# Norm statistics of the next batch in the last two groups of the turn before: FFN attention of a macaron block, one core

### What is the reference?

```python
def _forward(hs, ...):                       # hs = _layernorm(x), B, S = 8, 512; H = 16, KPH = 8
    Q = (hs @ q_w + q_b)...; K = (hs @ k_w + k_b)...; V = (hs @ v_w + v_b)...
    scores = einsum('bhsk,bhtk->bhst', Q[..., :KPH], K) / sqrt(KPH)
    ao = einsum('bhst,bhtv->bhsv', softmax(scores, axis=-1), V)
    mla_out = concatenate([ao, zeros]) @ o_w + o_b
    probs = softmax(mla_out @ router_w + router_b);  topw, topi = top_k(probs, 2)
    ... experts (gelu FFN) weighted by topw ...
    return hs + 0.3 * moe_out
x = x + 0.5 * ffn(_layernorm(x));  x = x + attn(_layernorm(x));  x = x + 0.5 * ffn(_layernorm(x))
```

### What was edited?

The statistics and the aggregation of batch f+1 move from groups 0 and 1 of its own turn to groups 14 and 15 of turn f, for f+1 = 2 to 7 (counted from START). Batches 0 and 1 keep the old place (`EARLY`). `refine` and `normalise` stay in groups 2 and 3. ACT's `root` moves from group 1 to group 0 for the batches whose statistics were moved. No instruction is added or dropped.

```diff
-            FRONT = {1: root, 5: evacuate_hsT, 6: evacuate_qk}
+            FRONT = {5: evacuate_hsT, 6: evacuate_qk}
...
+                    if f is not None and g == (1 if f < START + 2 else 0):
+                        root(f)
                     if f is not None and g in FRONT:
                         FRONT[g](f)
...
-            FRONT = {0: statistics, 1: deviation, 2: refine, 3: normalise}
+            EARLY = {0: statistics, 1: deviation}
+            FRONT = {2: refine, 3: normalise}
+            AHEAD = {14: statistics, 15: deviation}
+            fronts = {a: Steps(dve, dve_front, a, A_FRONT) for a in range(START, END)}
...
-                s_front = Steps(dve, dve_front, f, A_FRONT) if f is not None else None
+                s_front = fronts[f] if f is not None else None
+                ahead = f + 1 if f is not None and START < f < END - 1 else None
...
+                        if f is not None and f < START + 2 and g in EARLY:
+                            EARLY[g](f, s_front, i % HQ)
                         if f is not None and g in FRONT:
                             FRONT[g](f, s_front, i % HQ)
+                        if ahead is not None and g in AHEAD:
+                            AHEAD[g](ahead, fronts[ahead], i % HQ)
```

### Where does the old version spend its time?

How to read it: one execution, slowest core, us unless ns; L and a number is a source line. 1 busy time by engine, 2 the same in 40 slices (tenths; PEclk the granted TensorE clock), 3 DMA queues, 4 the chain that set the end, 5 groups by cost and what they waited for, 6 DMA issues and landing times. The chain is left out here.

```text
span 2245.7 us, 40893 instructions
## 1 busy us (share of the span) xinstructions
PE 1848.4 (82%) x12392; PEld 1021.6 (45%) x12393; DVE 1484.8 (66%) x3529; ACT 936.7 (42%) x1694; POOL 553.3 (25%) x640
## 2 busy tenths in 40 slices
PE   1799999999759994999999954899999998499930
PEld 1433333332249982676666641223333332299920
DVE  2678888888244444888887743878888884344423
ACT  0156666666612222444444310266666667122200
POOL 2222232331122214111110002213323311322256
PEclk9889999999979996999999975799999999699965
DMA  8325333321022223111110024354333220122245
GB/s 195 64 54 131 66 59 67 70 54 22 13 72 74 71 69 129 29 39 39 39 39 12 19 52 86 63 119 91 64 61 69 56 34 12 57 74 70 73 138 183
DMA packets 154622, 153.21 MB, mean 68 GB/s; under 512 B 20364, under 2 KB 145036, under 8 KB 154124
## 3 DMA queue, kind: packets, MB, share of 16 engines
q1 hardware_dynamic: 113600, 98.95, 19.5%
q10 hardware_dynamic: 30636, 27.21, 4.5%
q0 software_dynamic: 10240, 25.18, 4.0%
HBM read 86.60 MB, written 58.20 MB: 64 GB/s over the span
## 5 line engine op out<-in xcount | busy, mean ns | idle before, releaser
L588 DVE TENSOR_REDUCE f_M<-bank 128x1 f32<-128x512 f32 x1024 | 674.6, 686 | 193.4 <-PE bank L858 183.5
L498 ACT ACTIVATE f_PT<-bank 128x512 f32<-128x512 f32 x1024 | 572.9, 596 | 295.5 <-PE bank L875 290.7
L858 PE MATMUL bank<-f_KS,f_QS 96*128 96x512 bf16 x1024 | 404.1, 401 | 75.8 <-DVE f_M L588 39.9
L875 PE MATMUL bank<-f_QS,f_KS 99*128 99x512 bf16 x1024 | 394.0, 389 | 44.4 <-ACT f_PT L498 31.5
L875 PEld LDWEIGHTS bank<-f_QS,f_KS 99*128 99x128 bf16 x1024 | 99.7, 99 | 421.9 <-ACT f_PT L498 304.8
L885 PE MATMUL bank<-f_PT,f_V 128*32 128x512 f32 x2048 | 273.0, 607 | 0.0
L858 PEld LDWEIGHTS bank<-f_KS,f_QS 96*128 96x128 bf16 x1024 | 100.9, 99 | 206.1 <-DVE f_M L588 138.5
L1119 PE MATMUL bank<-f_room,f2m_gT 128*128 x568 | 136.0, 383 | 0.3 <-ACT f2m_gT L1055 0.3
L1119 PE MATMUL bank<-f_room,f1m_gT 128*128 x568 | 136.0, 383 | 0.1
L427 POOL DMA_INDIRECT routed_rows<-f_AO,f_rows_i x128 | 124.6, 973 | 42.1 <-issue 42.1
L1055 ACT ACTIVATE f1m_gT<-f1m_hb 128x512 f32<-128x512 f32 x71 | 44.7, 630 | 155.2 <-DVE f1m_hb L1076 155.2
(11 more groups left out here) (254 smaller groups left out, 2922.8 us busy)
## 6 DMA issues: line engine op xcount, KB each, us to landing
f_QS<-q_parts SPq DMA_DIRECT2D x192, 64.0 KB
f_KS<-k_parts SPq DMA_DIRECT2D x168, 64.0 KB
expert_rows<-f1m_y ACTq DMA_DIRECT2D x71, 128.0 KB, 1.8
expert_rows<-f2m_y ACTq DMA_DIRECT2D x71, 128.0 KB, 1.7
xr<-f_xr SPq DMA_DIRECT2D x16, 512.0 KB, 3.1
f_room<-in_L_ffn_w SPq DMA_DIRECT2D x2, 4096.0 KB, 21.6
q_parts<-f_q SPq DMA_DIRECT2D x16, 384.0 KB, 2.5
k_parts<-f_k SPq DMA_DIRECT2D x16, 384.0 KB, 2.5
```

The source lines that it names most:

```text
L498: act.activation(PT[:, i % 8, :], SCE[i % 2][:, :], ACT.Exp).then_inc(probs_ready, 1)
L588: dve.tensor_reduce(M[:, t, h:h + 1], SCM[(a * SC + i) % 3][:, :], AX.X, ALU.max).then_inc(scm_drained, 1)
L858: pe.matmul(SCM[(a * SC + i) % 3][:, :], QS[par][0:K_MAX, h, t * P:(t + 1) * P], KS[par][0:K_MAX, h, :], start=True, stop=True).then_inc(s ...
L875: pe.matmul(SCE[i % 2][:, :], KS[par][0:K_EXP, h, t * P:(t + 1) * P], QS[par][0:K_EXP, h, :], start=True, stop=True).then_inc(sce_filled, 1)
```

### How long did it take before?

| | |
|---|---|
| median of 3 runs | 2254.07 us (2248.26 to 2256.01) |
| the profiled execution | 2247.4 us, of which its span 2245.7 us |
| busy in the span: PE, DVE, ACT, POOL | 1848.4 us (82%), 1484.8 us (66%), 936.7 us (42%), 553.3 us (25%) |
| first FFN's attention (turns f=1 to the last) | 66 to 615 us of the span |
| second FFN's attention | 1386 to 1920 us of the span |
| one turn with all four stages | 63.25 us |

### Did it help?

Faster: a run takes 1.2% less time than it did.

The changed kernel takes 2226.32 us in the median (2219.44 to 2229.0, 4 runs), the kernel before 2254.52 in the same comparison. The ratio is 0.9875, with a 95% interval of 0.9846 to 0.9905: faster by 1.25%, 28 us, where 20.6 were forecast. The interval is 21 to 35 us, so the forecast gain lies just outside it; the time itself lies in the stated range of 2225 to 2242, low in it. The profiled execution took 2226.73 us, its span is 2225.0, 20.7 less than the span before.

A forecast was written before the change was run, and what follows sets the result against it. DVE was taken to set the pace from a turn's start through group 4, PE from group 5. Savings of 19.3 (f=3 to 7) plus 2.0 (f=2) minus 0.7 (f=1) gave 20.6 us: 2254.07 to 2233.5, range 2225 to 2242.

The forecast's parts named there:

- The full turns: Turns f=3 to 7 of both FFNs: DVE work leaving groups 0 and 1 saves 1.93 us each, 19.3 in all.
- The turn without a front, s=7: Groups 0 and 1 without statistics: first maximum to first `divide` takes 6.21 us, against 8.14 in f=5.
- The end of the turn: Groups 14 and 15: the added DVE work costs nothing in turns f=2 to 6, hidden by group 15's slower pace.
- The cover at item 63: Group 15: maximum 60 ends at 374.10, 0.09 us before PE's item 63 needs it.
- `root` at no cost: ACT, group 1 to group 0: moving `root` costs nothing, covered by about 1.0 us of idle ACT.
- The way of `mT`: Group 14: `evacuate_mT` and SP's store and load come 0.33 us later, covered by 1.94 us in a full turn.
- the 0.33: End of turn f=1, both FFNs: the later store and load cost 0.33 us each, bounds 0 and 1.93.
- Turn f=2: Its start, at clock 0.54 with PE nearly the bound: gains 1.0 us per FFN, between 0.72 and 1.45.
- rival (c): Groups 5, 6 and 15: PE pauses at the turn's edge, its clock falls, 15.5 us more a turn; 2264, chance 0.04.
- (a): Group 1: PE and ACT already bind, so only group 0's `bn_stats` count, 1.45 us a turn; 2238.9, chance 0.12.
- (b): End of the turn: no cover, PE waits for all moved work; 2 us slower, 2256, chance 0.07.
- (d): Groups 5 or 6: the early end of group 4 is waited away, no change, 2254; chance 0.03.

### Why was the prediction right, and where it was too small?

**The full turns: right.** Forecast 1.93 us a turn, 19.3 in all; measured 63.25 - 61.31 = 1.94 in the typical turn and 19.7 in all ten. The turn without a front, s=7, was the best row for it: it had the groups 0 and 1 of the changed kernel already in it (6.21 us to the `divide`, 6.25 after). The terms hold singly too: leaving aggregation and `ve` in group 1 costs 0.5 where 0.48 was forecast.

**The end of the turn: right, and for the reason given.** Without the added work the turn is no shorter, and with twice the statistics it is longer by 1.1. The cover at item 63 was put at 0.09 and is 0.24. The mis-sized term is the distance of the maxima: 0.64 was worked out from a merged row in which DVE stood idle for 0.05 us before the last maximum; where DVE does not wait, the maxima follow each other at 0.60 (in the row at 372.17 above, 1.28 - 0.69 = 0.59). Three distances make 0.12 of the 0.15.

**`root` at no cost**: right for the full turns, shown by the kernel that leaves it in group 1; for f=2 it is not shown.

**The way of `mT`**: covered in full turns, as said. For f=1 the 0.33 can't be seen in the scatter of that turn. In the second FFN the store took 6.16 us after, from 1422.15 to 1428.31, and `score` started 2.54 after the load:

```profile
1422.15 0.30 SPq L332 DMA_DIRECT2D m_parts<-f_mT  x1
1428.31 0.24 SPq L334 DMA_DIRECT2D f_QS<-m_parts  x1
```
```profile
1430.85 0.38 PE L885 MATMUL bank<-f_QS,f_KS 99*128 99x512 bf16 x1 [2.76 <-issue]
```

Forecast 5.50 and 2.49 from the earlier trace rows.

**Turn f=2: the step that failed.** Forecast 1.0 us, measured 3.55 in both FFNs. The prediction took the clock of 0.54 as given and asked how much of DVE's time PE could use at that speed, between 0.72 and 1.45. But the low clock was itself an effect of what was removed: PE stood waiting for DVE's buffers, did 29 matmuls in 11 us, and stayed slow. With the statistics gone it does 46 and gets its full clock back sooner. The clock, for which the sum had no term, is worth about 1.9 us or somewhat more; DVE's work is the other 1.1 to 1.6, and its forecast of 1.0, with bounds of 0.72 and 1.45, was not far off. The clock stood in the prediction only as rival (c), as a loss. The Trainium skill's rule cited there (TensorE: Matmul & The Clock Gate, Part 1), that activity releases the throttled clock, was used to calm a fear and not to price the gain; the runs of f=2 agree with it (0.54 to 0.84).

**The total.** By the turns: 19.7 + 2 x 3.55 = 26.8 us, and nothing that can be measured for f=1. The medians gave 28.2 and 27.2. The forecast had 20.6; the missing 5.1 of f=2, the 0.7 charged to f=1 and 0.4 of the full turns make up the difference. The range held the time although a term was missing: its largest sum, 22.2, taken from the median would end at 2231.9, above the measured 2226.32. It was taken from the profiled execution, 6.7 lower, and that this room was enough is luck. That the two spans differ by 20.7, the forecast number, is an accident too: of the 26.8, 8.6 went in the two turns f=1, longer by 7.4 and 1.2 after, and 2.5 came back outside these turns.

**The rivals.** (a) falls by the kernel that moves only the statistics, (b) by the one without them, and (d) by the full turns of 61.3. (c) fell the other way round: the clock rose.

### What carries over to other kernels?

Where an engine paces one part of a loop and idles in another, look for a turn of the same loop that lacks the work to be moved: it has the result in it already. The room at the other end is measured from the waiting engine, by how far ahead of its buffer's release it is, item by item, and not by the idle time of the engine that gets the work. And where a stretch runs at a low TensorE clock, ask whether TensorE waits there for what the edit removes; then the clock is part of the gain.

### What did the runs show of the hardware?

- TensorE's clock in the start of f=2 follows its activity: 0.53 to 0.55 in all kernels in which batch 2's statistics stood there, 0.69 to 0.84 in all in which they did not, and 0.84 in the kernel that had them and 16 small matmuls in each turn f=2. In the kernels with batch 2's statistics moved, not doubled, and no small matmuls, f=2 took 56.9 to 57.7 us at 0.76 and more, and 58.3 to 58.5 at 0.69. Useless matmuls made the kernel before 0.2% faster.
- In the turn f=1 of the first FFN the same instructions took 61.2 to 69.2 us from one execution to the next, with mean clocks from 0.91 to 0.76. One profile is not enough to compare a stretch in which the clock changes often.
- The small store of the maxima took 1.90 us in a full turn before and 1.40 in the same turn after (issued at 367.68, the load behind it at 369.08) and 5.0 to 6.2 at the end of f=1 in the second FFN, over all profiles. What it shares the queues with there was not tried.
